# Expert 0's weights staged apart, later tiles' rows asked for earlier, and routing in three pieces

**Profiler page.** One profiled execution on the slowest core, in us unless ns is written; L12 is line 12 of the kernel. 1 busy time (PEld: TensorE's weight loads), 2 busy tenths in 40 slices (PEclk: granted clock), 3 DMA queues, 4 the chain that ended last, 5 costly groups with the idle time before them and its releaser, 6 DMA issues.

```text
span 579.2 us, 12128 instructions
## 1 busy us (share of the span) xinstructions
PE 503.4 (87%) x3418; PEld 469.5 (81%) x3419; DVE 345.3 (60%) x906; ACT 269.7 (47%) x575; POOL 306.9 (53%) x291
## 2 busy tenths in 40 slices
PE   1485855555999999999999999999999999999992
PEld 0474855445999999998999999999999999999992
DVE  4978688761665455647564756476537654665661
ACT  4787955141433444453455345534543454434530
POOL 3104677878923385469425833584459434924233
PEclk9999999985999999999999999999999999999997
DMA  4874543775452316423542254226412642232213
GB/s 127 260 255 129 167 168 112 220 208 169 148 130 40 49 30 183 77 37 121 100 72 37 91 127 73 36 84 135 69 26 74 160 53 40 49 49 29 27 18 38
DMA packets 41738, 58.19 MB, mean 100 GB/s; under 512 B 5504, under 2 KB 35328, under 8 KB 41568
## 3 DMA queue, kind: packets, MB, share of 16 engines
q0 software_dynamic: 18208, 35.27, 27.0%
q1 hardware_dynamic: 23168, 22.38, 13.6%
q10 hardware_dynamic: 320, 0.04, 0.0%
HBM read 32.40 MB, written 25.28 MB: 100 GB/s over the span
## 4 chain that ended last, share of the span: by engine, by line
PE 61%; POOL 7%; issue 7%; DVE 5%; ACT 4%; DMA 3%; ACTq 1%; POOLq 1%; DVEq 0%; SPq 0%
PE ps L1218 28%; PE ps L1255 20%; PE ps L1257 10%; POOL sent_rows L489 4%; PE ps L1200 2%; DMA out_dram<-y,dest 2%; POOL wts L528 2%; DVE hid_hi L1036 1%; ACT z L582 1%; PE ps L1133 1%; ACT wts L713 1%; ACT h_t L594 1%; DVE y_raw L1055 1%; DMA got<-sent_rows 1%; ACT hid L680 1%
## 5 line engine op out<-in xcount | busy, mean ns | idle before, releaser
L1218 PE MATMUL ps<-hin_hi,wts 128*128 128x256 f32 x1184 | 222.6, 286 | 3.4 <-DVE hin_lo L1015 3.4
L515 POOL DMA_INDIRECT out_dram<-y,dest x74 | 121.8, 1646 | 184.5 <-ACT y L702 129.5
L1255 PE MATMUL ps<-wts,hid_hi 128*128 x592 | 209.8, 395 | 0.9 <-DVE y_raw L1058 0.9
L1218 PEld LDWEIGHTS ps<-hin_hi,wts 128*128 128x128 f32 x1184 | 187.3, 192 | 4.2 <-issue 4.1
L1218 PE MATMUL ps<-hin_lo,wts 128*128 128x256 f32 x592 | 167.7, 283 | 0.0
L1257 PE MATMUL ps<-wts,hid_lo 128*128 x592 | 165.5, 280 | 0.0
L680 ACT ACTIVATE hid<-ps,b 128x256 f32<-128x256 f32 x296 | 113.2, 488 | 76.5 <-DVE dest L1030 68.4
L1255 PEld LDWEIGHTS ps<-wts,hid_hi 128*128 128x128 f32 x592 | 111.0, 188 | 26.7 <-issue 1.5
L1218 PEld LDWEIGHTS ps<-hin_lo,wts 128*128 128x128 f32 x592 | 113.7, 192 | 0.0
L1257 PEld LDWEIGHTS ps<-wts,hid_lo 128*128 128x128 f32 x592 | 111.2, 188 | 0.0
L702 ACT ACTIVATE y<-y_raw,gate 128x256 f32<-128x256 f32 x74 | 37.7, 510 | 151.9 <-DVE y_raw L1058 151.9
(11 more groups left out here) (172 smaller groups left out, 391.4 us busy)
## 6 DMA issues: line engine op xcount, KB each, us to landing
stage<-in_L_cond_exp_w_dram POOLq DMA_DIRECT2D x16, 1024.0 KB, 8.4
got<-sent_rows SPq DMA_DIRECT2D x37, 265.0 KB, 3.1
xin<-in_x_dram SPq DMA_DIRECT2D x8, 512.0 KB, 5.6
out_dram<-xr SPq DMA_DIRECT2D x8, 512.0 KB, 3.5
sent_rows<-pad_rows SPq DMA_DIRECT2D x9, 265.0 KB, 4.6
out_dram<-y,dest POOLq DMA_INDIRECT x74, 3.9
b_all<-in_L_cond_exp_b_dram SPq DMA_DIRECT2D x1, 1024.0 KB, 7.7
sent_rows<-rows,slot_u POOLq DMA_INDIRECT x64, 3.1
```

The source lines that it names most:

```text
L515: nc.gpsimd.indirect_dma_start(out=out, out_offset=bass.IndirectOffsetOnAxis(ap=dest[:, i, r:r + 1], axis=0), in_=y[:, i % 2, r, :], in_of ...
L1218: last = nc.tensor.matmul(hid_ps[:, k // 2, (k % 2) * ET:(k % 2 + 1) * ET], wts[:, off:off + P], part[:, i, tokens], start=(c == 0 and w = ...
L1255: nc.tensor.matmul(y_ps[r], hid_hi[:, i, tokens], w_sides[:, bass.ds(slot, 1), :, cols], start=(k == 0), stop=(k == FC - 1), skip_group_ch ...
```

**Starting point.**

- time, median of 3 runs: 582.56 us (580.88 to 582.77)
- the profiled execution: its time, its span: 580.8 us, 579.2 us
- busy share of the span: PE 87%, PEld 81%, DVE 60%, POOL 53%, ACT 47%
- engines on the chain that ended last: PE 61%, POOL 7%, issue 7%, DVE 5%, ACT 4%, DMA 3%

**Task.**

```python
x = rotate(x, theta, phi)                                   # also added to the result
h = (x - x.mean(-1)) * rsqrt(x.var(-1) + 1e-05) * ln_g + ln_b
h = (h - h.mean(1)) * rsqrt(h.var(1) + 1e-08)               # over the 256 tokens of a sequence
h = h * gamma[subject] + beta[subject]                      # gamma, beta: a small network of the subject
probs = softmax(h @ router_w);  gates, idx = top_k(probs, 2);  gates = gates / gates.sum(-1)
hid  = relu(h @ exp_w1[e] + exp_b1[e])                      # for the experts in idx
eout = hid @ exp_w2[e] + exp_b2[e]
out  = x + sum(gate * eout)
```

**Change tried.**

- Expert 0's weights no longer pass through `stage`: `exp_w1[0]` is loaded into `hid` and `exp_w2[0]` into a new buffer `first_w2`. Expert 1's are loaded into `stage` after the fourth rotation, where GpSimd did so between its sends ahead of pair 5. Their high parts are copied by ScalarE in the iterations of the first, second and third routing.
- The low part of expert 0's first-layer weights is computed between the last two routings, that of its second-layer weights after the first step of the tile loop; both stood ahead of the last two routings. TensorE's first layer of tile 0 waits for the former alone.
- `EARLY` is (4, 4, 2, 1) where it was (4, 2, 1).
- `route` becomes `route_first`, `route_second` and `route_rest`, which stand after the statistics of an iteration's tokens, ahead of its Newton step, and at its end. ScalarE's `gate_exp` moves ahead of `normalise`, TensorE's `rank` ahead of `turn`, and the logits of the last pair ahead of the last but one `rank`.

```diff
@@ -31,7 +31,7 @@
 MAXT = N * TOPK // ET + E - 1
 SURE = N * TOPK // ET
 
-EARLY = (4, 2, 1)
+EARLY = (4, 4, 2, 1)
 RB = 4
 UNROLL = 4
 STAGES = 3
@@ -189,6 +189,7 @@
             xin = sb_early("xin", [P, 2, PT, D])
             z = sb_early("z", [P, 2, PT, D])
             h_t = sb_early("h_t", [P, 2, DC, PT * P])
+            first_w2 = sb_early("first_w2", [P, FC * D])
         hid_hi = sb("hid_hi", [P, 2, FC * ET], F32R)
         hid_lo = sb("hid_lo", [P, 2, FC * ET], F32R)
 
...
@@ -460,7 +463,12 @@
                            allow_small_or_imprecise_dtypes=True).then_inc(consts, 1)
 
             pool.wait_ge(rotated, 2)
-            load_expert(0)
+            pool.dma_start(hid[:].rearrange("p (c f) -> p c f", c=DC),
+                           exp_w1[0].rearrange("(c p) f -> p c f", p=P)).then_inc(first_w_in, 16)
+            pool.dma_start(first_w2[:].rearrange("p (c d) -> p c d", c=FC),
+                           exp_w2[0].rearrange("(c p) d -> p c d", p=P)).then_inc(first_w_in, 16)
+            pool.wait_ge(rotated, 4)
+            load_expert(1)
             def split_static(e):
                 for q in range(PIECES):
                     cols = slice(q * PIECE, (q + 1) * PIECE)
@@ -480,9 +488,6 @@
             for g, pairs in enumerate(GROUPS):
                 pool.wait_ge(slots_ready, g + 1)
                 for n in pairs:
-                    if n == PAIRS - 3:
-                        pool.wait_ge(w_ready, 1)
-                        load_expert(1)
                     pool.wait_ge(rows_filled, n + 1)
                     for i in range(n % RB * PT, (n % RB + 1) * PT):
                         for k in range(TOPK):
@@ -614,11 +619,15 @@
                 act.wait_ge(log_ready, n + 1)
                 nc.scalar.activation(rs0[:], log_v[:], ACT.Exp, scale=-0.5).then_inc(rs0_ready, 1)
 
-            def high_half(e, h):
-
-                act.wait_ge(stage_in, 32 * (e + 1))
-                cols = slice(h * (WE // 2), (h + 1) * (WE // 2))
-                return nc.scalar.copy(wts[:, 2 * e * WE + cols.start:2 * e * WE + cols.stop], stage[:, cols])
+            def high_first(part, src):
+
+                act.wait_ge(first_w_in, 32)
+                return nc.scalar.copy(wts[:, part], src)
+
+            def high_second():
+
+                act.wait_ge(stage_in, 32)
+                nc.scalar.copy(wts[:, 2 * WE:3 * WE], stage[:]).then_inc(w_high, 1)
 
             products(0, 0)
             products(0, 1)
@@ -641,15 +650,17 @@
                     products(n + 1, 0)
                     products(n + 1, 1)
                 inverse_roots(n)
+                if routed_at(n):
+                    gate_exp(routed_at(n) - 1)
                 normalise(n)
                 apply_norm(n - 1)
                 fill_rows(n - 2)
-                if routed_at(n):
-                    gate_exp(routed_at(n) - 1)
-                    if routed_at(n) == 1:
-                        high_half(0, 0)
-                    if routed_at(n) == 2:
-                        high_half(0, 1).then_inc(w_high, 1)
+                if routed_at(n) == 1:
+                    high_first(slice(0, DC * FF), hid[:])
+                if routed_at(n) == 2:
+                    high_first(slice(DC * FF, WE), first_w2[:]).then_inc(w_high, 1)
+                if routed_at(n) == 3:
+                    high_second()
             inverse_roots(PAIRS)
             fill_rows(PAIRS - 2)
             apply_norm(PAIRS - 1)
@@ -682,9 +693,6 @@
                                                             bias=b1[:, i, k:k + 1])
                                 if k % 2 == 1:
                                     last.then_inc(hid_read, 1)
-                            if isinstance(t, int) and t == 0:
-                                high_half(1, 0)
-                                high_half(1, 1).then_inc(w_high, 1)
 
                 if first_before_next(s):
                     evict()
@@ -709,7 +717,7 @@
                         with act.If(split > 0):
                             e = act.value_load(table[0:1, T_EXPERT, bass.ds(t, 1)], min_val=0, max_val=E - 1)
                             slot = act.value_load(table[0:1, T_SLOT, bass.ds(t, 1)], min_val=0, max_val=1)
-                            act.wait_ge(stage_in, (e + 3) * 32)
+                            act.wait_ge(stage_in, (e + 2) * 32)
                             nc.scalar.copy(wts[:, bass.ds(slot * (2 * WE), WE)], stage[:]).then_inc(w_high, 1)
 
             tile_loop(act, step)
@@ -898,20 +906,31 @@
                 nc.vector.tensor_scalar(full[:, jj], thresholds[:, jj.start + 1:jj.stop + 1], carry[0:1, 0:1], None,
                                         ALU.is_le).then_inc(full_known, 1)
 
-            def route(g):
-                pairs, tt, rr = GROUPS[g], tiles_of(g), rows_of(g)
-                count = tt.stop - tt.start
-                shape = [P, count, E]
-                lg = logit_ps[:, tt.start * E:tt.stop * E].rearrange("p (i e) -> p i e", e=E)
-                dve.wait_ge(logits_ready, pairs[-1] + 1)
-                best(lg, mx1, at1, oh1, tt)
-                nc.vector.scalar_tensor_tensor(lg2[:, tt], oh1[:, tt], FAR, lg, ALU.mult, ALU.add).then_inc(logits_read, 1)
+            def logits_of(g):
+
+                tt = tiles_of(g)
+                return logit_ps[:, tt.start * E:tt.stop * E].rearrange("p (i e) -> p i e", e=E)
+
+            def route_first(g):
+                tt = tiles_of(g)
+                dve.wait_ge(logits_ready, GROUPS[g][-1] + 1)
+                best(logits_of(g), mx1, at1, oh1, tt)
+                nc.vector.scalar_tensor_tensor(lg2[:, tt], oh1[:, tt], FAR, logits_of(g), ALU.mult,
+                                               ALU.add).then_inc(logits_read, 1)
+
+            def route_second(g):
+                tt = tiles_of(g)
                 dve.wait_ge(logits_read, g + 1)
                 best(lg2[:, tt], mx2, at2, oh2, tt)
                 nc.vector.tensor_tensor(dm[:, tt], mx2[:, tt], mx1[:, tt], ALU.subtract).then_inc(dm_ready, 1)
                 if g >= 1:
                     dve.wait_ge(ranks, g)
                 nc.vector.tensor_tensor(mask[:, tt], oh1[:, tt], oh2[:, tt], ALU.add).then_inc(mask_ready, 1)
+
+            def route_rest(g):
+                pairs, tt, rr = GROUPS[g], tiles_of(g), rows_of(g)
+                count = tt.stop - tt.start
+                shape = [P, count, E]
                 for n in pairs:
                     if n >= RB:
                         dve.wait_ge(rows_sent[n % RB], 16 * TOPK * PT * (n // RB))
@@ -935,18 +954,19 @@
                     nc.vector.tensor_scalar(tok[:], tok[:], float(GT * P), None, ALU.add)
                 nc.vector.tensor_copy(slot_u[:, :, rr], slot_f[:, :, tt]).then_inc(slots_ready, 1)
 
-            def low_halves(e):
-
-                for h in range(2):
-                    cols = slice(h * (WE // 2), (h + 1) * (WE // 2))
-                    hi = slice(2 * e * WE + cols.start, 2 * e * WE + cols.stop)
-                    lo = slice(hi.start + WE, hi.stop + WE)
-                    last = nc.vector.tensor_tensor(wts[:, lo], stage[:, cols], wts[:, hi], ALU.subtract)
-                last.then_inc(w_ready, 1)
+            def low_first(part, src):
+
+                lo = slice(part.start + WE, part.stop + WE)
+                return nc.vector.tensor_tensor(wts[:, lo], src, wts[:, part], ALU.subtract)
 
             style_start()
             dve.wait_ge(trig, 2)
             link(nc.vector.tensor_scalar(minus_sn[:], sn[:], -1.0, None, ALU.mult))
+            def route(g):
+                route_first(g)
+                route_second(g)
+                route_rest(g)
+
             rotate_first(0)
             style_embedding()
             rotate_first(1)
@@ -975,16 +995,20 @@
             for n in range(2, PAIRS):
                 rotate(n)
                 token_stats(n)
+                if routed_at(n):
+                    route_first(routed_at(n) - 1)
                 link(time_stats(n - 1))
                 token_moments()
                 link(time_moments())
                 token_variances()
                 time_variances()
+                if routed_at(n):
+                    route_second(routed_at(n) - 1)
                 newton(n)
                 token_shift(n)
                 time_coefs(n - 1)
                 if routed_at(n):
-                    route(routed_at(n) - 1)
+                    route_rest(routed_at(n) - 1)
                     if routed_at(n) == 2:
                         early_full(4)
                     if routed_at(n) == 3:
@@ -994,10 +1018,10 @@
             time_variances()
             newton(PAIRS)
             time_coefs(PAIRS - 1)
-            dve.wait_ge(w_high, 1)
-            low_halves(0)
             route(len(GROUPS) - 2)
             early_full(1)
+            dve.wait_ge(w_high, 1)
+            low_first(slice(0, DC * FF), hid[:]).then_inc(first_low, 1)
             route(len(GROUPS) - 1)
 
 
@@ -1060,6 +1084,7 @@
 
 
```

(17 more changed lines are left out.)

**Effect.** The kernel needs nearly the same time, 0.37% more.

| | before | changed |
|---|---|---|
| time, median of 20 runs each | 581.51 us | 583.55 us |
| ratio to before, 95% interval | | 1.0037 [1.0021, 1.0053] |
| the profiled execution: time, span | 580.8, 579.2 us | 582.66, 581.1 us |

What follows compares the result with a forecast made beforehand. Between about 95 and 140 us, rows on their way from routing to tiles were taken to bound the kernel, not TensorE. Tile 1 starting 15.5 us earlier, with nothing given back, led to 567 us, range 560.5 to 577.

Steps and rivals of the forecast that it cites:

- TensorE waits 10.88 us for tile 2's load, and asking earlier ends that wait: Before tile 1's first layer: asking for tile 2 after pair 5, at 120.71 instead of 132.10, stops its load being last wait.
- What moves the start of tile 1's first layer moves the end: From about 146 us TensorE is the limit, so a shift in tile 1's start shifts the kernel's end.
- The load of tile 2 lands near 118 us and is no longer the last wait: Ahead of tile 1's first layer: tile 2's load, asked for after pair 5, should land near 118 us.
- Next comes VectorE's chain, through the split of tile 0's hidden rows to the rounding of tile 1's rows: After tile 2's load, VectorE is next: it splits tile 0's hidden rows until 127.07, then rounds tile 1's rows.
- That chain loses the waits of 1.94 and 1.14 us, 5 us in all, and tile 1 starts near 122.5: VectorE's chain sheds these and other small waits, 5 us in all; tile 1 starts near 122.5 instead of 138.07, 15.5 us.
- Weights apart and ScalarE's copies out of the way: Expert 1's weight load leaves the place between GpSimd's sends, and ScalarE's copies for expert 1 leave too; no separate size.
- Tiles not full at the new places: Strongest way to a slower end: tile 1, not full after four pairs, loads after all sends, about 588 us; slower 0.11.

**Why the prediction was wrong.**

**The main cause.** The first piece of the routing was put between two batches of statistics in VectorE's in-order stream, at a place where its logits are not computed yet, and it stops everything behind it for 4.4 us in each of three iterations. This place alone cost about 8 us: with the first piece moved behind the variances, and all else as changed, the kernel took 575.43 us instead of 583.55. The logits of a pair come out of a chain through ScalarE and TensorE that starts with the coefficients which VectorE wrote just before. The third of these iterations in the changed kernel, in the timeline (start us, us, instruction [idle before, releaser]):

```profile
85.08 1.41 DVE L823 BATCH_NORM_STATS2 st<-xr 128x6 f32<-128x256 f32 x4
85.27 1.90 ACT L599 ACTIVATE h_t<-ps,co_b,co_a 128x256 f32<-128x256 f32 x4
...
85.42 1.97 PE L1158 MATMUL ps<-ident,z 128*128 128x128 f32 x8 [3.86 <-ACT z L587]
...
87.22 3.58 PE L1172 MATMUL ps<-rw,h_t 128*128 128x8 f32 x16
...
90.84 0.22 DVE L897 TENSOR_REDUCE mx<-ps 128x8 f32<-128x64 f32 x1 [4.35 <-PE ps L1172]
...
92.27 1.42 DVE L831 BATCH_NORM_STATS2 st_t<-ps 128x6 f32<-128x256 f32 x4
...
95.02 0.21 ACT L618 ACTIVATE log_v<-var_e 128x8 f32<-128x8 f32 x1 [6.95 <-DVE var_e L854]
```

VectorE is free at 86.49. What the next statistics read (the turn, L1158) is there at 87.39, but ahead of them stands L897, whose logits (L1172) end at 90.80; the statistics start at 92.27, and ScalarE, which needs the variances, stands idle for 6.95 us. In the kernel before the same statistics waited 0.99 us for the turn, and the logits, which ended at 85.93, were there before VectorE came to the routing at 87.16:

```profile
82.55 1.43 DVE L823 BATCH_NORM_STATS2 st_t<-ps 128x6 f32<-128x256 f32 x4 [0.99 <-PE ps L1133]
...
93.39 0.17 DVE L936 CAST slot_u<-slot_f 128x16 uint32<-128x16 f32 x1
```

The Trainium skill's page "PSUM — Partial Sum Buffer", section "Engine vs sequencer instructions", says that the queues of ScalarE, VectorE and GpSimd are strict FIFO. The trace agrees for VectorE: the statistics, whose input is there at 87.39, start only when the routing piece ahead of them is done, 4.9 us later.

The engines of the front part go in step with these iterations, so the delay stays, in part. Of the 13.2 us of waits 6.3 are left at the slots of the loop's last group (the places of the rows of the third group of pairs), which were ready at 99.72 instead of 93.39 us: other waits of the kernel before, such as the 0.99 us for the turn, are gone. GpSimd's sends, which wait for these slots in both kernels, ran dry for 4.10 us (0.75 before):

```profile
99.72 0.17 DVE L955 CAST slot_u<-slot_f 128x16 uint32<-128x16 f32 x1
...
100.17 0.96 POOL L494 DMA_INDIRECT sent_rows<-rows,slot_u  x1 [4.10 <-DVE slot_u L955]
...
101.64 1.43 DVE L831 BATCH_NORM_STATS2 st_t<-ps 128x6 f32<-128x256 f32 x4 [1.64 <-PE ps L1158]
...
102.17 3.61 ACT L630 CAST wts<-stage 128x4096 fp32r<-128x4096 f32 x1
...
106.17 0.17 DVE L861 TENSOR_TENSOR sq<-rs 128x8 f32<-128x8 f32 x1 [1.97 <-ACT rs L620]
...
115.29 0.19 DVE L943 TENSOR_TENSOR place<-ps,carry 128x32 f32<-128x32 f32 x1 [4.72 <-PE ps L1194]
...
123.90 0.69 DVE L1039 TENSOR_TENSOR hin_lo<-ps,hin_hi 128x512 fp32r<-128x512 f32 x1
```

With the routing put back whole into the end of the iterations, and all else of the change kept, the kernel took 574.41 us instead of 583.55. With the three pieces alone put into the kernel before it took 588.27 us instead of 580.71. With only the first piece moved behind the variances, where its wait is 0.52 us or less, the third group's slots came 8.1 us earlier than in the changed kernel (91.60), the first layer of tile 1 started 8.2 us earlier (132.13), and the time was 8.1 us less (575.43). In that kernel VectorE still waits 1.60 and 1.95 us where the fence has 1.64 and 1.97, for the turn and for ScalarE, which copies expert 1's weights ahead of its logarithm; with the routing whole these waits are 0 and 0.29 us. They come with the other moves around the pieces, which were not tried one by one.

**A second cause** is the line at 115.29 of that fence. The last but one rank (TensorE's matmuls that count the rows ahead of each row in its expert) was put behind the logits of the last pair in TensorE's stream, and VectorE waits 4.72 us for it. Putting the rank first again took the kernel with whole routing from 574.41 to 569.59 us.

**Point by point.**

- *TensorE waits 10.88 us for tile 2's load, and asking earlier ends that wait.* Right. With `EARLY` changed alone the kernel took 572.43 us instead of 580.71, and the wait was 0.52 us.
- *What moves the start of tile 1's first layer moves the end.* Right, to within 2.3 us:

| kernel | first layer of tile 1 starts, us | span, us | span less start |
|---|---|---|---|
| before | 138.07 | 579.2 | 441.1 |
| changed | 140.28 | 581.1 | 440.8 |
| early loads alone | 129.60 | 571.0 | 441.4 |
| changed, routing whole | 130.67 | 572.9 | 442.2 |
| changed, routing whole, rank first | 125.97 | 569.1 | 443.1 |
| before, routing in pieces | 145.01 | 587.0 | 442.0 |

The changed kernel with the first piece later (start 132.13 us) is left out, as TensorE stopped for 4.98 us near 440 us in its trace. TensorE's clock does not tell the six apart: the granted clock is 0.50 when that layer starts, after the waits ahead of it (1.2 GHz, the lower of its two levels), and it is back at 1.00 after 4.1 us in the changed kernel, 4.8 in the one before and 4.5 to 5.0 in the others.

- *The load of tile 2 lands near 118 us and is no longer the last wait.* The second half is right, the time is not: in the changed kernel the load was issued at 124.65 us. With the routing and the rank put back it was issued at 119.72, and TensorE still waited 3.65 us for it, ahead of 2.10 us for VectorE.
- *Next comes VectorE's chain, through the split of tile 0's hidden rows to the rounding of tile 1's rows.* Right: in the changed kernel the first layer of tile 1 waits 6.06 us for that rounding.
- *That chain loses the waits of 1.94 and 1.14 us, 5 us in all, and tile 1 starts near 122.5.* Wrong, and this step decided the outcome. The old waits did go, but the moves brought new ones: 13.2 us in three waits for logits, and 4.72 us for the rank, and tile 1's first layer started at 140.28. The split ended at 139.59 instead of 127.07, 12.5 us later where 5 us earlier was forecast: 6.3 us from the slots of the third group, 1.64 and 1.7 from the two waits behind them, 4.72 from the rank, less the 1.94 that went. The forecast had counted the waits in front of the old places, and put those at the new places at nothing, without asking when the input of a piece is there; no wait at a new place was among its ways to a slower end. The rows to ask it of were at hand. In the kernel before, in the first routed iteration:

```profile
34.74 1.41 DVE L815 BATCH_NORM_STATS2 st<-xr 128x6 f32<-128x256 f32 x4
...
36.94 3.58 PE L1147 MATMUL ps<-rw,h_t 128*128 128x8 f32 x16
```

The logits (L1147) ended at about 40.5 us, and the place of the first piece, behind the token statistics (L815), was reached at 36.15: the difference is the wait of 4.4 us that came.
- *Weights apart and ScalarE's copies out of the way.* Right in direction. The kernel with the early loads and the new weights, with the old order of routing and rank, took 569.59 us, the early loads alone 572.43. The intervals, 0.9764 to 0.9825 and 0.9819 to 0.9873, just overlap, but all four executions of the one (568.42 to 570.72) lie below all four of the other (571.69 to 572.64), and its first layer of tile 1 starts 3.6 us earlier. So the weights probably help by about 3 us; which part of that move does it was not tried.
- *Tiles not full at the new places*, the named way to a slower end, did not happen: all four tiles were loaded at their new places.

So, by the medians: early loads with the weights apart take 11.1 us off (580.71 to 569.59), the rank behind the logits gives 4.8 back (574.41), and the routing in pieces another 9.1 (583.55, which was measured in other runs; by the ratios, 0.988 to 1.0037, it is the same 1.6%). About 8 of these 9.1 us are the place of the first piece (8.1 by the medians, 7.4 by the ratios, 0.991 to 1.0037).

**What to carry to other kernels.**

When work is moved forward in an engine's in-order stream, look up when its input is ready and compare that with the time at which the engine gets to the new place: an early place with a late input is a wait in front of everything that follows, and an engine with idle time can still set the pace by what it holds up. Time the two in the trace of the kernel before; a gap in an engine's stream is free for a piece of work only if that work's input is there when the gap opens. When a change has several parts, try each alone: here one constant was worth 8.3 us, and two moves made for the same end more than ate it.

**What the runs showed of the hardware beside that.**

GpSimd's sends take 0.97 us each, but one that begins during a long subtraction on VectorE, of weights or of hidden rows, takes longer. In the changed kernel's timeline:

```profile
116.70 2.27 DVE L960 TENSOR_TENSOR wts<-hid,wts 128x2048 fp32r<-128x2048 f32 x1
116.70 3.11 POOL L494 DMA_INDIRECT sent_rows<-rows,slot_u  x1 [0.30 <-issue]
...
123.94 0.97 POOL L494 DMA_INDIRECT sent_rows<-rows,slot_u  x1 [0.30 <-issue]
124.51 2.28 DVE L960 TENSOR_TENSOR wts<-first_w,wts 128x2048 fp32r<-128x2048 f32 x1
...
125.21 2.42 POOL L494 DMA_INDIRECT sent_rows<-rows,slot_u  x1 [0.30 <-issue]
...
136.50 1.23 DVE L1062 TENSOR_TENSOR hid_lo<-hid,hid_hi 128x1024 fp32r<-128x1024 f32 x1
...
136.88 1.68 POOL L494 DMA_INDIRECT sent_rows<-rows,slot_u  x1 [0.30 <-issue]
```

The two sends at 116.70 and 125.21 cost 3.6 us more than two others; in the kernel before, two sends during the 4.48 us of subtractions took 1.96 and 1.90 us. The three slow sends shown ended 0.83 to 0.84 us after the end of the subtraction in which they began, though they began 0 to 0.7 us into it. The other way round nothing is seen: the subtraction at 124.51 began during the send of 123.94 and took no longer than the other (2.28 and 2.27 us). The page "SBUF — State Buffer" of the Trainium skill, section "SBUF: two separate sides", tells of one pair of ports that VectorE and GpSimd share as an exclusive lock, held for a whole instruction by whichever starts first, and says that a VectorE operation with two inputs in SBUF counts only against a GpSimd operation that reads SBUF. That a send waits for the end of the subtraction agrees with it; that the subtraction does not wait for a send already under way is not what the page would lead one to expect. No run here took the subtraction away, so that the ports are the cause is argued, not shown.
